# One merge operation over two adjacent PSUM banks, and one logarithm over both halves of the gates, in a gated-linear-attention and quantised-FFN layer

**Profile.** One profiled execution on the slowest core, in us unless ns is written; L12 is line 12 of the kernel. 1 busy time (PEld: TensorE's weight loads), 2 busy tenths in 40 slices (PEclk: granted clock), 3 DMA queues, 4 the chain that ended last, 5 costly groups with the idle time before them and its releaser, 6 DMA issues.

```text
span 2038.1 us, 32083 instructions; the slowest of 8 cores (2033.3 to 2038.1 us)
## 1 busy us (share of the span) xinstructions
PE 1992.2 (98%) x9776; PEld 902.9 (44%) x9776; DVE 882.8 (43%) x1435; ACT 772.1 (38%) x1267; POOL 536.9 (26%) x739
## 2 busy tenths in 40 slices
PE   5999999999999999999999999999999999999998
PEld 2444444444444444444444444444444444444443
DVE  2567777878767777755102212320321222013202
ACT  3567655666656766630312203004012031040130
POOL 3322233322222223333700050230500501404200
PEclk9999999999999999999999999999999999999999
DMA  9956564657545454578347066173380560651631
GB/s 155 171 151 185 160 176 114 163 167 195 169 138 148 124 134 137 163 187 210 118 116 194 1 158 152 32 178 102 78 201 32 135 176 4 173 134 48 180 104 62
DMA packets 186675, 276.50 MB, mean 136 GB/s; under 512 B 111392, under 2 KB 128032, under 8 KB 183008
## 3 DMA queue, kind: packets, MB, share of 16 engines
q1 hardware_dynamic: 182608, 253.04, 45.3%
q0 software_dynamic: 3904, 21.40, 6.5%
HBM read 215.83 MB, written 54.53 MB: 133 GB/s over the span
## 4 chain that ended last, share of the span: by engine, by line
PE 93%; DVE 2%; DMA 2%; issue 1%; ACT 1%; DVEq 0%; POOL 0%; SPq 0%; POOLq 0%; ACTq 0%
PE r L757 22%; PE r L702 11%; PE r L538 10%; PE r L623 10%; PE r L598 9%; PE o L725 7%; PE r L725 7%; PE pt L725 3%; PE psc L725 3%; PE r L672 2%; PE o L651 2%; PE o L656 1%; PE o L739 1%; PE r L739 1%; PE r L529 1%
## 5 line engine op out<-in xcount | busy, mean ns | idle before, releaser
L864 ACT ACTIVATE mem<-r,cols 128x512 bf16<-128x512 f32 x256 | 199.3, 779 | 798.0 <-PE r L757 798.0
L757 PE MATMUL r<-mem,wts 128*128 128x512 bf16 x2048 | 443.5, 379 | 0.6 <-ACT mem L864 0.6
L757 PEld LDWEIGHTS r<-mem,wts 128*128 128x128 bf16 x2048 | 200.3, 98 | 242.4 <-issue 1.0
L473 POOL TENSOR_SCALAR lnc<-lnc 128x1 f32<-128x1 f32 x64 | 31.5, 492 | 832.2 <-DVE lnc L1016 734.0
L623 PE MATMUL r<-wts,mem 128*128 128x512 bf16 x1024 | 242.6, 380 | 2.6 <-DVE mem L897 1.6
L538 PE MATMUL r<-mem,wts 128*128 128x512 bf16 x1024 | 236.7, 385 | 5.8 <-DVE mem L889 3.9
L598 PE MATMUL r<-wts,mem 128*128 128x512 bf16 x1024 | 241.9, 379 | 0.0
L702 PE MATMUL r<-wts,mem 128*128 128x512 bf16 x1024 | 222.2, 379 | 0.0
L1035 DVE TENSOR_TENSOR mem<-r,mem 128x512 f32<-128x512 f32 x64 | 44.2, 690 | 375.5 <-PE r L702 375.5
L725 PE MATMUL r<-mem 128*128 128x512 bf16 x640 | 190.8, 379 | 0.8 <-DVE mem L1053 0.8
L725 PE MATMUL o<-mem 128*128 128x512 bf16 x640 | 190.7, 379 | 0.6 <-DVE mem L1053 0.6
(11 more groups left out here) (95 smaller groups left out, 2127.0 us busy)
## 6 DMA issues: line engine op xcount, KB each, us to landing
mem<-wpj_s SPq DMA_DIRECT2D x120, 512.0 KB, 4.4
mem<-WfcT SPq DMA_DIRECT2D x64, 512.0 KB, 5.1
mem<-WpjT SPq DMA_DIRECT2D x64, 512.0 KB, 4.2
og_s<-mem SPq DMA_DIRECT2D x128, 128.0 KB, 4.3
mem<-xin SPq DMA_DIRECT2D x32, 512.0 KB, 6.9
y<-mem SPq DMA_DIRECT2D x31, 512.0 KB, 5.8
mem<-Wo SPq DMA_DIRECT2D x16, 512.0 KB, 5.2
wfc_s<-mem SPq DMA_DIRECT2D x32, 256.0 KB, 3.4
```

What stands on the lines that cost most here:

```text
L757: mm = e.matmul(out=R[o % 2][:], lhsT=wfc[:, o * 1024 + k * 128:o * 1024 + (k + 1) * 128], rhs=x1T[:, k * 512:(k + 1) * 512], start=(k == ...
L864: e.activation(out=h1[:, o * 512:(o + 1) * 512], in_=R[o % 2][:], func=AF.Gelu, scale=col(C_SF), bias=col(C_BFC + o)).then_inc(s["ac_h"], 1)
```

**Starting point.**

| what | us |
|---|---|
| median of 3 runs (lowest, highest) | 2040.33 (2039.12, 2040.59) |
| the profiled execution | 2039.68 |
| its span, slowest core | 2038.1 |
| TensorE (PE) busy | 1992.2 (98%) |
| VectorE (DVE) busy | 882.8 (43%) |
| ScalarE (ACT) busy | 772.1 (38%) |
| GpSimd (POOL) busy | 536.9 (26%) |

**Task.**

```python
gk = jax.nn.log_sigmoid(h @ Wgk1 @ Wgk2 + bgk2) / GATE_NORM
...
b = jnp.cumsum(g_c, axis=2)
q_g = q_c * jnp.exp(b) * scale
k_intra = k_c * jnp.exp(-b)
k_state = k_c * jnp.exp(b_last - b)
...
scale = jnp.max(jnp.abs(w)) / qmax
wq = jnp.clip(jnp.round(w / scale), -qmax - 1, qmax) * scale
...
base = jnp.einsum('bsi,oi->bso', x, Wq) + b
lora = jnp.einsum('bsr,or->bso', jnp.einsum('bsi,ri->bsr', x, A), B)
return base + SCALING * lora
```

**Modification.** The merge of a weight piece becomes one 128x1024 operation that reads r2 and r3 as one tensor of two adjacent banks, and signals once instead of twice; both halves of the state's update, and the store, wait for that one signal. The Ln of the gates becomes one 128x1024 operation, started after both Exp; both scans wait for it.

```diff
@@ -137,7 +137,7 @@
         return "ve_am", upto(p, ("af", "ap"))
     if KINDS[p][0] in ("wo", "bf", "bp"):
         return "ac_pc", upto(p, ("wo", "bf", "bp"))
-    return "ve_mg", 2 * upto(p, ("qf", "qp"))
+    return "ve_mg", upto(p, ("qf", "qp"))
 
 
 def out_slot(p):
@@ -197,6 +197,7 @@
         eq = [mem[:, i * 512:(i + 1) * 512] for i in range(4)]
         ek = [mem[:, 2048 + i * 512:2048 + (i + 1) * 512] for i in range(4)]
         sp = [f32(4096 + i * 1024, 512) for i in range(2)]
+        sp2, bb2 = f32(4096, 1024), f32(6144, 1024)
         bb = [f32(6144 + i * 1024, 512) for i in range(2)]
         qg, ki = mem[:, 8192:12288], mem[:, 12288:16384]
         xT = [mem[:, 16384 + i * 4096:16384 + (i + 1) * 4096] for i in range(2)]
@@ -222,7 +223,9 @@
         ring = [mem[:, 45056 + i * 2048:45056 + (i + 1) * 2048] for i in range(4)]
         bpj = f32(53248, 1024)
 
-        R = [es.enter_context(nc.psum_tensor("r%d" % i, [128, 512], F32)) for i in range(4)]
+        R = [es.enter_context(nc.psum_tensor("r%d" % i, [128, 512], F32)) for i in range(2)]
+        R23 = es.enter_context(nc.psum_tensor("r23", [128, 1024], F32))
+        R += [R23[:, 0:512], R23[:, 512:1024]]
         O = [es.enter_context(nc.psum_tensor("o%d" % i, [128, 512], F32)) for i in range(2)]
         psc = es.enter_context(nc.psum_tensor("psc", [128, 512], F32))
         pt = es.enter_context(nc.psum_tensor("pt", [128, 512], F32))
@@ -658,7 +661,7 @@
                     e.wait_ge(s["ve_kt"], u + 1)
                     for d in range(2):
                         if pq is not None:
-                            e.wait_ge(s["ve_mg"], 2 * q_number(pq) + d + 1)
+                            e.wait_ge(s["ve_mg"], q_number(pq) + 1)
                         elif g in GK_AT and g not in QK_AT:
                             e.wait_ge(s["ac_e"], 2 * GK_AT[g] + d + 1)
                         elif g in T1_AT and d == 0:
@@ -774,9 +777,8 @@
                     o = 2 * (q % 4) + oo
                     e.activation(out=sp[oo], in_=R[2 + oo][:], func=AF.Exp, scale=-1.0,
                                  bias=col(C_NB + o)).then_inc(s["ac_e"], 1)
-                for oo in range(2):
-                    e.wait_ge(s["ac_e"], 2 * q + oo + 1)
-                    e.activation(out=sp[oo], in_=sp[oo], func=AF.Ln, bias=1.0).then_inc(s["ac_l"], 1)
+                e.wait_ge(s["ac_e"], 2 * q + 2)
+                e.activation(out=sp2, in_=sp2, func=AF.Ln, bias=1.0).then_inc(s["ac_l"], 1)
 
             def gate_out(q, halves):
                 for oo in halves:
@@ -874,7 +876,7 @@
                 e.tensor_copy(out=t1a, in_=R[2][:]).then_inc(s["ve_t1"], 1)
 
             def scan(q, oo):
-                e.wait_ge(s["ac_l"], 2 * q + oo + 1)
+                e.wait_ge(s["ac_l"], q + 1)
                 if q >= 1:
                     e.wait_ge(s["ac_eq"], 6 * (q - 1) + 3 * oo + 3)
                 e.tensor_tensor_scan(out=bb[oo], data0=msk0, data1=sp[oo], initial=0.0, op0=ALU.mult,
@@ -925,16 +927,14 @@
                                     scalar2=None).then_inc(s["ve_scl"], 1)
                     e.wait_ge(s["ve_scl"], v0 + 8)
 
-            def merge(p, hf):
+            def merge(p):
                 n = q_number(p)
                 slot, val = out_slot(p)
                 e.wait_ge(s["ac_mg"], n + 1)
-                if hf == 0:
-                    e.wait_ge(s["qs%d" % slot], 16 * (val - 1))
+                e.wait_ge(s["qs%d" % slot], 16 * (val - 1))
                 e.wait_ge(s["pe_lo"], 2 * n + 2)
-                e.scalar_tensor_tensor(out=qb[slot][:, hf * 512:(hf + 1) * 512],
-                                       in0=wst[p % 3][:, hf * 512:(hf + 1) * 512], scalar=MAGIC,
-                                       op0=ALU.subtract, in1=R[2 + hf][:], op1=ALU.add).then_inc(s["ve_mg"], 1)
+                e.scalar_tensor_tensor(out=qb[slot], in0=wst[p % 3], scalar=MAGIC, op0=ALU.subtract,
+                                       in1=R23[:], op1=ALU.add).then_inc(s["ve_mg"], 1)
 
             e.memset(wgk2, 0.0).then_inc(s["ve_z"], 1)
             e.wait_ge(s["nbl"], 16)
@@ -954,8 +954,7 @@
                 if g in T1_AT:
                     t1_out(T1_AT[g])
                 if quantised(g) is not None:
-                    merge(quantised(g), 0)
-                    merge(quantised(g), 1)
+                    merge(quantised(g))
                 if 0 <= z < NS:
                     e.wait_ge(s["gp_r"], z + 1)
                     if z >= 4:
```

**Effect.** About level: a run takes 0.32% more time than it did.

The changed kernel took 2045.73 us (median of 7 runs, 2045.29 to 2046.96) against 2039.84 us (7 runs, 2037.86 to 2040.92) of the kernel before: a ratio of 1.0032, 95% interval 1.0022 to 1.0041. It is slower by about 6 us, a little beyond the range that was forecast.

What follows compares the result with a forecast made beforehand. TensorE was taken to bound the kernel. 2040.3 us plus 1 for merges and 1 for the start-up's logarithm, less some tenths for freer engines, gave 2042.0 us, range 2038.0 to 2045.5 us.

Steps and rivals of the forecast that it cites:

- TensorE is the bound, and work saved on VectorE and ScalarE is worth nothing by itself: Where the change acts, TensorE is busy nearly throughout; saved operations are worth only what they take out of its waits.
- Merges, +1 us: Each merge TensorE waits for costs 0.1 to 0.2 us more; about five merges, some more become tight: +1 us.
- In the steady steps a scan mostly starts after other VectorE work, so nothing moves: Logarithm in the steady steps: scans mostly start after other VectorE work, so a single Ln moves nothing there.
- The start-up, +1 us: Before the first k projection: one Ln delays the first scan about 0.5 us, in a chain run twice: +1 us.
- The strongest way to a slower end: Several dozen merges waiting for ScalarE's rounding become tight, each costing TensorE 0.1 us or more: 2047 us; slower by over 0.2%: 0.11.

**Why the prediction was wrong.**

The main cause of the slower kernel is the single logarithm over both gate halves, by its later release of the first scan. With the logarithm alone as one operation the kernel took 2044.95 us against 2039.93 us (1.0024, interval 1.0012 to 1.0036); with the merge alone 2040.42 us (1.0004, interval 0.9995 to 1.0014); and with both logarithms left as two operations but both scans made to wait for the second, it was already slower at 1.0016 (1.0006 to 1.0025). In the mean span of the eight cores, which moves less from run to run than the slowest one, these three are 4.4, 0.85 and 3.1 us over the kernel before.

- **TensorE is the bound, and work saved on VectorE and ScalarE is worth nothing by itself**: right. VectorE's busy time fell by 3.9 us and the time rose by 6 us.
- **Merges, +1 us**: right in size. Merge alone gave a ratio of 1.0004, 0.8 us of 2040, with an interval that holds zero, and in the mean of the cores 0.85 us (0.2 to 1.5). The pair's 1.28 us became 1.22 us, and TensorE's merge waits rose by 1.3 us in the mean of the cores with the whole change, by 2.7 us with the merge alone.
- **"In the steady steps a scan mostly starts after other VectorE work, so nothing moves"**: this is the step that failed. "Mostly" was true and did not carry the conclusion. The scans that do wait for the logarithm, 12 on the slowest core and two of them in the start-up, stand in front of the scaling of the second half of k, which frees the bank of TensorE's next projection. A step that has a wait of 0.32 us before has 0.95 us after; the number of such waits on a core went from 1 to 3 up to 2 to 7. TensorE's waits for k rose from 1.4 to 3.1 us in the mean of the cores and from 1.6 to 6.1 us on the slowest. By the ratios, the steps' logarithms are the 0.0018 between the whole change with the start-up's logarithms split (1.0022) and the merge alone (1.0004): 3.7 us where the forecast had none. Each of the two ratios is uncertain by 0.001, so this is good to 2 or 3 us only; the same difference in the mean span of the eight cores is 2.5 us.
- **The start-up, +1 us**: mechanism right, size too small. The longer chain was seen: the wait for the first scaled q grew by 1.15 us in the mean of the cores. What was left out is the clock. The longer wait is followed by the k projection at the lower of TensorE's two clocks, in whole or in part, on seven cores instead of three, 5.3 us or more for 16 matmuls that take 3.61 us at full clock, 1.2 us more in the mean. Not all of that is the longer wait: in kernels that kept the start-up's logarithms apart the slowed cores were three, five and six. Wait and clock are 2.4 us together in these two traces; splitting the start-up's logarithms again moved the ratio from 1.0032 to 1.0022, which is 2.0 us. Widening the start-up's logarithms alone gave 1.0000 (0.9976 to 1.0024), too wide an interval to confirm that by itself, with one run of the kernel before 22.7 us above the next; but the medians, 2040.93 against 2038.69 us, are 2.2 us apart, and the mean span of the eight cores is up by 1.8 us (0.7 to 2.9).
- **The strongest way to a slower end, several dozen merges that wait for ScalarE's rounding all turning tight**: not what happened. By the trace before, 24 of the 64 merges waited for ScalarE, fewer than the forecast had, and TensorE waited for merges 7 to 10 times a core before (two waits a merge at most) and 4 to 6 times after (one a merge). The merge is the harmless half of the change.

The sum was 2042 us with 2045.5 us at the top of the range; the missing term for the steps, 2.5 to 3.7 us, and the missing clock in the start-up, about 1 us, are about the difference to 2045.73 us.

**What to carry to other kernels.**

Two half operations with two signals are a pipeline: the consumer of the first half starts while the second is being made. Joining them saves a fixed cost (here 0.06 us for a merge; the logarithm, 0.09 us shorter, lost it again by having to wait for both of its inputs) and delays the first consumer by nearly a half's length (here 0.5 us); do it where that consumer waits for something else anyway, and not where it stands in front of the bottleneck engine. To price it, look at the few steps in which the consumer did wait, not at what most steps do, and follow what stands behind the consumer on its own engine. A wait of the matmul engine should be priced with the matmuls after it, which may run at half clock.

**What the runs showed that was not expected.**

- One VectorE operation over two adjacent PSUM banks, 128x1024 with a float32 operand in each, took 1.22 us: no price at the border of the banks.
- Moving the scans of 29 steps behind the scaling of k cost 23 us more (2069.20 us, against 2045.73 us for the whole change in another set of runs), although it took away every wait that it was meant to take away. In their place TensorE's waits for ScalarE's Silu rose from 1.15 to 11.0 us in the mean of the cores and those for merges from 6.7 to 15.8 us. The Silu stands behind the scans' Exps on ScalarE; why the merges came later was not tried by itself.
- A wait of 2.29 us in the middle of the run, behind more than 20 us at full clock, was followed by 8 matmuls in 3.12 us instead of 1.89 us; the granted clock from 254 to 256 us was 0.50.
